# A software-pipelined loop over graph groups, written out turn by turn on every engine

### What is the reference?

```python
def mobius_add(x, y, c):
    x2 = _sqnorm(x); y2 = _sqnorm(y)
    xy = jnp.sum(x * y, axis=-1, keepdims=True)
    num = (1.0 + 2.0 * c * xy + c * y2) * x + (1.0 - c * x2) * y
    den = 1.0 + 2.0 * c * xy + c * c * x2 * y2
    return num / jnp.maximum(den, MIN_NORM)

def _L0_gnn_ref(x, adj, att_w, att_b):       # x (64, 128, 128), adj (64, 128, 128)
    x_t = logmap0(x, C)
    left = x_t @ att_w[:D]
    right = x_t @ att_w[D:]
    att = jax.nn.sigmoid(left[:, :, None] + right[:, None, :] + att_b) * adj
    x_local = logmap(x[:, :, None, :], x[:, None, :, :], C)
    support_t = jnp.einsum('bij,bijd->bid', att, x_local)
    return expmap(x, support_t, C)

def _L1_gnn_ref(x, adj, W1, b1, W2, b2, gamma, beta):
    hi = jnp.einsum('bsh,hk->bsk', x, W1[:H])
    hj = jnp.einsum('bsh,hk->bsk', x, W1[H:])
    h = jax.nn.relu(hi[:, :, None, :] + hj[:, None, :, :] + b1)
    y = jnp.einsum('bijk,kl->bijl', h, W2) + b2
    y = _layernorm(y, gamma, beta)
    return jnp.einsum('bij,bijh->bih', adj, y)

x = _layernorm(x + _L0_gnn_ref(x, adj, ...), axis=-1)
x = _layernorm(x + _L1_gnn_ref(x, adj, ...), axis=-1)
```

### Which lines change?

The hardware loop of `run_groups` is gone. Python's own loop now calls `body` with an integer for each stage in every turn (19 turns on PE and POOL, 20 on ACT and DVE, 16 on SyncE), so each engine's program holds every turn in a row. Semaphore waits are for constants and the addresses of slices are constants. The operations, their order and the conditions of the waits stay the same. Helpers such as `distance`, which put a wait's value in a register when it came from the loop's register, get an integer and don't.

```diff
--- before.py
+++ after.py
@@ -257,17 +257,8 @@
 
         def run_groups(eng, body, lags):
 
-
-
-            def turn(t):
+            for t in range(groups + lags):
                 body(*(t - lag if 0 <= t - lag < groups else None for lag in range(lags + 1)))
-
-            for t in range(lags + 1):
-                turn(t)
-            with eng.Fori(1, groups - lags) as g:
-                body(*(g + lags - lag if lag < lags else g for lag in range(lags + 1)))
-            for t in range(groups, groups + lags):
-                turn(t)
 
 
         @block.sync
```

### Where does the old version spend its time?

One profiled execution on the slowest core, in us unless ns is written; L12 is line 12 of the kernel. 1 busy time (PEld: TensorE's weight loads), 2 busy tenths in 40 slices (PEclk: granted clock), 3 DMA queues, 4 the chain that ended last, 5 costly groups with the idle time before them and its releaser, 6 DMA issues. The chain is left out here.

```text
span 619.1 us, 15635 instructions
## 1 busy us (share of the span) xinstructions
PE 505.0 (82%) x3700; PEld 374.6 (61%) x3700; DVE 478.9 (77%) x1595; ACT 445.5 (72%) x1557; POOL 301.3 (49%) x884
## 2 busy tenths in 40 slices
PE   0563989899898989889897988988897988878882
PEld 0452667676666666676766666666666667665662
DVE  3546788888888787887888888888888878886734
ACT  3334888878687787867788787868778786868661
POOL 0364447375554537365463646556463736544202
PEclk9999999999999899998999999999999899999997
DMA  5111011111111001111111011111110011000000
GB/s 146 34 63 40 6 48 36 52 52 53 52 51 51 33 32 37 51 51 51 51 51 37 14 51 51 51 51 51 51 50 32 20 51 51 17 19 19 18 18 35
DMA packets 15355, 26.69 MB, mean 43 GB/s; under 512 B 2096, under 2 KB 2864, under 8 KB 15328
## 3 DMA queue, kind: packets, MB, share of 16 engines
q1 hardware_dynamic: 10720, 18.00, 8.9%
q10 hardware_dynamic: 4608, 8.39, 4.0%
HBM read 17.99 MB, written 4.19 MB: 36 GB/s over the span
## 5 line engine op out<-in xcount | busy, mean ns | idle before, releaser
L1429 PE MATMUL bank<-si,tb 128*128 128x128 bf16 (+1 forms) x384 | 98.3, 302 | 0.0
L1430 PE MATMUL bank<-sj,tb 128*128 128x128 bf16 (+1 forms) x384 | 97.9, 301 | 0.0
L1442 PE MATMUL bank<-w2c,ht 128*128 128x128 f32 x640 | 94.4, 292 | 0.0
L1442 PEld LDWEIGHTS bank<-w2c,ht 128*128 128x128 f32 x640 | 78.9, 194 | 18.3 <-issue 18.3
L708 ACT ACTIVATE sq<-bank 128x128 f32<-128x128 f32 x320 | 83.9, 282 | 3.5 <-PE bank L1442 2.8
L1106 DVE TENSOR_TENSOR sit<-bank,rstd 128x512 f32<-128x512 bf16 x80 | 55.1, 688 | 24.1 <-PE bank L1416 10.6
L708 ACT ACTIVATION_READ_ACCUMULATOR sq<-bank 128x1 f32 x320 | 68.2, 213 | 0.0
L1453 PE MATMUL bank<-z,sit 128*128 128x128 f32 x512 | 67.6, 275 | 0.0
L1453 PEld LDWEIGHTS bank<-z,sit 128*128 128x128 f32 x512 | 62.3, 192 | 0.0
L350 POOL TENSOR_TENSOR w<-w,adjt 128x512 f32<-128x512 f32 x16 | 21.1, 1316 | 84.4 <-ACT w L618 66.6
L1440 PE MATMUL bank<-b2k,onesb 3*128 3x512 bf16 x80 | 30.6, 382 | 36.4 <-ACT ht L690 35.9
(11 more groups left out here) (215 smaller groups left out, 1370.9 us busy)
## 6 DMA issues: line engine op xcount, KB each, us to landing
xts<-x_t SPq DMA_DIRECT2D x16, 256.0 KB, 2.9
x_all<-x_n SPq DMA_DIRECT2D x16, 256.0 KB, 3.1
adjt<-adj_t SPq DMA_DIRECT2D x16, 256.0 KB, 2.5
adjs<-adj_n SPq DMA_DIRECT2D x16, 256.0 KB, 2.5
x_all<-x1s ACTq DMA_DIRECT2D x16, 256.0 KB, 2.6
out<-fo ACTq DMA_DIRECT2D x16, 256.0 KB, 2.3
ch<-c_fp SPq DMA_DIRECT2D x1, 416.0 KB, 3.7
cf<-c_f SPq DMA_DIRECT2D x1, 192.0 KB, 2.4
```

The costliest lines, as they stand in the source:

```text
L1429: mm(h_ps[:, cols_], tb[:, u, n, 0:128], si[:, s, cols_], start=(n == 0), stop=False)
L1430: last = mm(h_ps[:, cols_], tb[:, u, n, 128:256], sj[:, s, cols_], start=False, stop=(n == PARTS - 1))
L1442: last = mm(y_ps[:, cut(n)], ht[:, cut(n)], w2c[:, :], start=False, stop=(n == CH - 1))
```

### How long did it take before?

| | |
|---|---|
| median of three runs | 624.08 us (619.95 to 624.77) |
| profiled execution, its own time | 620.93 us |
| span of the profiled execution | 619.1 us |
| mean granted clock of TensorE | 0.985 |
| PE busy | 505.0 us, 82% |
| PE weight loads busy | 374.6 us, 61% |
| DVE busy | 478.9 us, 77% |
| ACT busy | 445.5 us, 72% |
| POOL busy | 301.3 us, 49% |
| instructions in the trace | 15635 |
| instruction queues q8 and q14 | 0.16 MB and 0.14 MB |

### Faster or slower?

Change in run time: -2.4%.

The written-out kernel takes 608.21 us (median of 6 runs, 606.82 to 609.49), the looped one 623.33 us (6 runs, 619.95 to 624.77). The ratio is 0.976 with a 95% interval of 0.9732 to 0.9788: 15.1 us less.

What follows compares the result with a forecast made beforehand. No engine was taken as full: a ring of waits through PE, ACT, DVE and PE again set the pace. Eleven turns by 1.1 us saved 12 us, 624 - 12 = 612 us, range 601 to 623.

Steps and rivals of the forecast that it cites:

- The sum of the turns: Whole kernel: eleven turns by 1.1 us make 12 us, about 2%, so 624 - 12 = 612 us.
- Step 1: Steady loop turns: 33.95 us partly written out against 35.08 us late, so the loop costs at most about 1.1 us each.
- a risk: Written-out turns drift to the later pace, as the loop seemed to; most gain is lost, time 620 us or above.
- Step 2: PE's weight loads: idle time put down to issue, 0.6 us ahead of one product, read as agreeing with the loop's cost.
- the further gain: PE and POOL during turn 4: if issue costs also sit there, the gain may come to 20 us.
- Step 3: Outside the loop's register work, waits and jump: every operation stays, prologue and epilogue, seven or eight turns, untouched.
- The strongest rival: Twelve turns: fetching straight code adds half a microsecond each, 630 us; called unlikely, slower by over 1% had chance 0.07.

### Why was the prediction right, and where its steps missed?

The prediction was 612 us with a range of 601 to 623; 608.2 us was measured. The sum of the turns came out close and two of its readings were wrong. That the total lies near the forecast is in part luck: falls of the clock and a later start, neither of them in the sum, worked against each other.

**The main cause.** The time was lost in gaps ahead of short operations of DVE, and they went with the registers. In the loop DVE works out semaphore values and addresses in registers, ahead of the instructions that need them. In one stretch of a turn, with short operations of 0.13 to 0.17 us among those of 0.35 and 0.68 us, it can't do so in time: from the copy of the two attention products to the third one-hot that stretch took 3.90 us in the loop and 3.07 us written out, with equal durations. ACT's distances wait for those one-hots: ACT stood 0.95 us ahead of a distance in the loop and 0.50 us after, and PE behind it 0.90 us and 0.53 us for ACT's hidden rows. With DVE alone put back in the loop the kernel took 620.25 us; with DVE alone written out, 610.37 us. With registers on DVE in that stretch alone and no loop at all, it took 618.63 us; with registers everywhere but there, 610.1 us, although that is 29 register instructions a turn against 18.

**Step 1, that the loop costs at most 1.1 us a turn: held.** The prediction set the one turn in which ACT and DVE were still written out, 33.95 us, beside a late turn of 35.08 us. The late written-out turn is 34.03 us, so the difference is 1.05 us, and over eleven turns some 11.5 us; the profiled executions give 10.3 us for it. The prediction also took the next distance, 34.24 us, for one with every engine in its loop, and set a risk on it: that written-out turns drift to a slower pace as the loop had seemed to. That reading was wrong. DVE's first register instruction of the loop stands at 154.46 us, in the middle of that distance (134.62 to 168.86 us), and the kernel after has 34.20 us there too. From the first whole turn of the loop on it is 35.05 us, so there was no drift, and there was none after: from 375.15 to 443.22 us two turns took 34.04 and 34.03 us. DVE's share is 0.84 us (34.87 us with its loop alone), ACT's 0.27 us (34.30 us).

**Step 2, that the issue gaps of PE are part of it: failed.** The prediction read 0.6 us of idle weight load put down to issue ahead of one product as a sign. With PE alone in the loop that row is still there and the kernel takes 607.17 us with turns of 34.03 us. POOL alone in the loop takes 607.32 us with turns of 33.92 us, so the further gain that the prediction allowed for, from PE and POOL, was not there either. PE's longer wait for ACT's hidden rows was an effect of DVE's and ACT's lateness: in one late turn it is 2.7 us in the looped kernel, 2.5 us with DVE alone in the loop, 1.7 us with PE alone and 2.0 us in the kernel after. The Trainium skill, "TensorE: Matmul & The Clock Gate", section "Architectural detail: the array is 16× 32×32, not 1× 128×128", gives TensorE an instruction queue of 64 and VectorE, ScalarE and GpSimdE 8 each. The runs agree in direction for PE, whose register work is hidden, and for DVE and ACT, whose work is not; but POOL's is hidden as well, so the depth alone does not sort the engines, and none of the runs measures one.

**Step 3, that nothing else moves: missed, twice.** The prediction named turns at a lower clock and then left them out of the sum. In the profiled execution of the loop TensorE's granted clock fell three times ahead of the end. The slices of PEclk before:

```profile
PEclk9999999999999899998999999999999899999997
```

The last digit, the 7, stands in both kernels. Two windows of before, with the clock as the number behind POOL's (x is the count of instructions):

```profile
200.00:205.00 5.00, 4.51 (x44) 3.55 (x42) 4.44 (x18) 2.45 (x7) 3.60 (x14) 1.00 0.00 0
208.70:212.10 3.40, 3.40 (x16) 2.14 (x15) 2.88 (x14) 2.50 (x9) 1.99 (x11) 0.52 0.00 0
```

That is 1.2 of 2.4 GHz for some 3.4 us, and the turn around it 36.3 us long in place of 35.08 us. The kernel after had no such fall. Another of the three, seen on PE's timeline, starts behind an idle 0.90 us and ends at 283.5 us:

```profile
279.41 0.38 PE L1440 MATMUL bank<-b2k,onesb 3*128 3x512 bf16 x1 [0.90 <-ACT ht L690]
279.72 1.63 PE L1442 MATMUL bank<-w2c,ht 128*128 128x128 f32 x8
...
287.25 1.16 PE L1442 MATMUL bank<-w2c,ht 128*128 128x128 f32 x8
```

All kernels with a steady turn of 34.6 us or more had three or four falls, all with 34.3 us or less had none or one. Of the 17 falls in those longer-turn kernels 16 begin 0.5 to 1.0 us behind the start of this same product, the one that waits for ACT's hidden rows behind the stretch of DVE. In the full turns that wait is 0.90 us in the loop, 0.79 us with DVE alone in it, and 0.53 us in the kernel after. That the shorter wait is what ended the falls is likely but not shown: the 0.90 us stand in other turns of the loop too, without a fall.

The second miss runs the other way. At the start TensorE's products came down to their short duration later in the execution after. The granted clock reads 1.00 for both in the profile there, so that this is the clock is read from the durations alone, which are those of the fallen clock above (0.63 against 0.38 us for 128x512). The timeline of PE, the same products in turn 2, before:

```profile
61.26 1.21 PE L1293 MATMUL bank<-wlr,xts 128*128 128x2 f32 x8
62.33 0.38 PE L1385 MATMUL bank<-tb,negb 128*128 128x512 bf16 x1
```

and after:

```profile
61.76 1.71 PE L1284 MATMUL bank<-wlr,xts 128*128 128x2 f32 x8
63.33 0.59 PE L1376 MATMUL bank<-tb,negb 128*128 128x512 bf16 x1
...
66.60 0.31 PE L1421 MATMUL bank<-sj,tb 128*128 128x128 bf16 x1
66.71 0.26 PE L1420 MATMUL bank<-si,tb 128*128 128x128 bf16 x1
66.81 0.22 PE L1421 MATMUL bank<-sj,tb 128*128 128x128 bf16 x1
```

Products of one size take 0.38 us from 62.33 us on before, and 0.59 us and more until some 66.7 us after. This code is the same in both. Of the other kernels some did so early and some late, whatever their loops (early with PE, ACT or POOL looped alone, late with DVE and POOL looped), so it isn't put down to the change.

**The sum of the two profiled executions.** From 134.62 to 523.30 us the looped kernel took 388.68 us for eleven turns, the written-out one from 136.58 to 511.31 us 374.73 us: 13.95 us less, of which three times 1.22 us, 3.7 us, are the turns with a fallen clock and 10.3 us the turn itself. The later start takes back 1.96 us, the end gives 0.2 us; together 12.2 us, the difference of the spans of 619.1 and 606.9 us. Of the eleven turns the first is as long in both (34.24 and 34.20 us), so that the 10.3 us lie in ten. The median of the looped kernel's runs lies 2.4 us above its profiled execution's 620.93 us; of its 30 timed executions beside the later kernels 21 show a mean clock of 0.979 to 0.984, against 0.985 in the profiled one, and all six of the written-out kernel show 0.994. So the fallen clock seems to carry more of the 15.1 us in the medians than in the profiles.

**The strongest rival, that longer straight code makes the engines stop to fetch it: did not happen.** The code queues moved 0.88 MB against 0.30 MB, and the written-out turns held 34.03 us.

### What carries over to other kernels?

Where several engines hand work to each other in a hardware loop, look for stretches of short operations on DVE or ACT and measure, start to start, the gaps that registers leave there: of the four gaps of 0.09 to 0.22 us here, two carry no note in the timeline, and registers in that stretch alone were worth 0.57 us of a 34 us turn. Writing out one engine can be enough: with DVE alone written out this kernel took 610.37 us, with all of them 608.21 us. Register work outside such a stretch cost 0.07 us a turn here, and that of PE and POOL nothing. A turn that is written out in the prologue of the same trace is a cheap forecast of what the loop costs, if it is looked up on each engine where its loop begins; count falls of the clock apart from it.

### What did the runs show of the hardware?

- A register instruction of DVE takes 0.04 to 0.06 us in the records, and the gap ahead of the operation behind a few of them was 0.1 to 0.2 us. The Trainium skill, "Perfetto Trace Analysis", section "Sequencer Loop", has the sequencer push engine instructions into a queue and execute control instructions itself in microcode; the trace agrees so far as 1.32 us of register instructions in a turn, placed outside the stretch, cost 0.07 us.
- A one-hot of DVE on 16-bit tiles (128x512) took 1.43 us instead of 0.34 us when POOL's 1.27 us addition on fp32 ran beside it from the start. Where POOL had begun 0.27 us ahead of it, it took 1.15 us: both times it ended some 0.15 us behind the addition. Where POOL began 0.2 us behind it, it took 0.34 us. The same extra microsecond (1.29 to 1.41 us) stands on one subtraction of DVE, in the closing layer norm, in each full turn of every kernel here, before and after, beside a POOL operation of 1.26 to 1.40 us. What the two engines contend for was not tested.
- TensorE's granted clock fell to 1.2 GHz for some 3.4 us at a time, which cost some 1.2 us each. PE had waited 0.89 and 0.90 us ahead of the product behind which each of the two falls shown here began; from 200 to 205 us, ahead of the first, it was busy for 4.51 of the 5 us. It fell three or four times in the kernels with the longer turns and at most once in the others.
